# Layer 1 of a graph network: three VectorE instructions of an edge group cut into four pieces each

### What does this kernel compute?

```python
row, col = edge_index[0], edge_index[1]
edge_input = jnp.concatenate([x[row], x[col]], axis=1)
t_emb = silu(t[:, None] * Wt + bt)
h = silu(edge_input @ W1 + t_emb + b1)
edge_output = h @ W2 + b2                      # 128 columns: 64 for the source, 64 for the target
update = jnp.concatenate([edge_output[:, :d], edge_output[:, d:]], axis=0)
out = segment_sum(update, jnp.concatenate([row, col]), num_segments=n)
```

### What does the change do?

The comparison of sources, the sum of the two projections and the sum with the time embedding each cover the eight tiles of a group (128 x 1024) in one VectorE instruction before, and in four instructions over two tiles each (128 x 256) after. The semaphore is raised by the last of the four.

```diff
-                        step.up(tt(same[:, h], by_tile(src_b[:, h]), src_c[:, h].unsqueeze(2).to_broadcast([P, U1, P]), ALU.is_equal))
+
+                        for u in range(0, U1, 2):
+                            ins = tt(same[:, h, u:u + 2], by_tile(src_b[:, h])[:, u:u + 2],
+                                     src_c[:, h, u:u + 2].unsqueeze(2).to_broadcast([P, 2, P]), ALU.is_equal)
+                        step.up(ins)
...
-                        step.up(tt(rows_s[:, h], rows_s[:, h], rows_t[:, h], ALU.add))
+                        for u in range(0, W1G, 2 * H):
+                            ins = tt(rows_s[:, h, u:u + 2 * H], rows_s[:, h, u:u + 2 * H], rows_t[:, h, u:u + 2 * H], ALU.add)
+                        step.up(ins)
...
-                        tt(arg, rows_s[:, h], t_emb, ALU.add).then_inc(arg_ready, 1)
+                        for u in range(0, W1G, 2 * H):
+                            ins = tt(arg[:, u:u + 2 * H], rows_s[:, h, u:u + 2 * H], t_emb[:, u:u + 2 * H], ALU.add)
+                        ins.then_inc(arg_ready, 1)
```

### What did one profiled run look like?

The page is one execution under the profiler, slowest core; times in us unless marked ns, Lnnn a source line. Parts: engine busy times, 40 slices in busy tenths (PEclk is TensorE's granted clock), DMA queues, the critical chain, the costliest instruction groups (busy, mean ns, idle before and its releaser), DMA issues.

```text
span 26037.0 us, 137330 instructions
## 1 busy us (share of the span) xinstructions
PE 2079.0 (8%) x10124; PEld 1665.8 (6%) x10124; DVE 8897.4 (34%) x27437; ACT 931.2 (4%) x1379; POOL 18867.1 (72%) x18343
## 2 busy tenths in 40 slices
PE   2000100000100021111111200010010001001001
PEld 2000100000100021111111200010010000001001
DVE  7444122222222245555555422222223322332333
ACT  0000000000000011111111000000000000000000
POOL 2777677777677778888888577767757776776775
PEclk9999999999999975555555555555555555555555
DMA  3111222222222234444444422212212211221221
GB/s 111 49 48 48 61 78 78 69 78 78 61 52 52 52 91 100 99 99 100 99 100 100 128 55 52 52 45 52 52 38 53 52 50 48 52 52 45 53 52 42
DMA packets 1143020, 1743.19 MB, mean 67 GB/s; under 512 B 390041, under 2 KB 609059, under 8 KB 1142800
## 3 DMA queue, kind: packets, MB, share of 16 engines
q0 software_dynamic: 763520, 710.75, 15.8%
q1 hardware_dynamic: 379456, 1032.02, 11.0%
HBM read 868.05 MB, written 876.33 MB: 67 GB/s over the span
## 4 chain that ended last, share of the span: by engine, by line
POOL 65%; issue 26%; DVE 3%; PE 3%; DMA 1%; POOLq 1%; ACT 1%; DVEq 0%; SPq 0%; ACTq 0%
POOL rows L458 51%; POOL by_src L507 9%; POOL rows L493 4%; POOL agg L482 1%; DVE big L1016 1%; PE ps_main L669 1%; PE ps_out L684 1%; DMA agg<-partial,nidx 0%; PE ps_main L663 0%; PE ps_out L695 0%; PE ps_main L761 0%; DVE rows L1398 0%; PE ps_main L718 0%; ACT hT L816 0%; DVE stats L1218 0%
## 5 line engine op out<-in xcount | busy, mean ns | idle before, releaser
L458 POOL DMA_INDIRECT rows<-table,idx x14112 | 13571.7, 962 | 5160.1 <-issue 5160.1
L1128 DVE SCALAR_TENSOR_TENSOR rows<-rows,mask_g 128x64 f32<-128x64 f32 x14112 | 4027.1, 285 | 9285.0 <-DMA rows<-table,idx 7294.2
L507 POOL DMA_INDIRECT by_src<-big,add_idx x1568 | 2553.3, 1628 | 489.8 <-issue 476.4
L493 POOL DMA_INDIRECT rows<-table_s,idx x1568 | 1670.8, 1066 | 478.0 <-issue 477.0
L1123 DVE TENSOR_TENSOR rows<-rows,edge_w 128x896 f32<-128x896 f32 x336 | 367.0, 1092 | 3349.5 <-DMA rows<-table,idx 3349.5
L650 PE MATMUL ps_last<-rows,chain 128*128 128x64 f32 x18 | 6.2, 446 | 16038.3 <-DVEq L1132 16038.3
L482 POOL DMA_INDIRECT agg<-partial,nidx x882 | 858.2, 973 | 538.8 <-issue 324.5
L737 PE MATMUL ps_main<-big,own 128*128 128x128 f32 x3136 | 725.4, 425 | 4443.6 <-ACT big L864 4443.6
L650 PEld LDWEIGHTS ps_last<-rows,chain 128*128 128x128 f32 x18 | 4.6, 313 | 16039.8 <-DVEq L1132 16039.8
L737 PEld LDWEIGHTS ps_main<-big,own 128*128 128x128 f32 x3136 | 678.0, 328 | 4491.0 <-issue 4491.0
L1016 DVE TENSOR_TENSOR big<-iota_h,big 128x1792 bf16<-128x1792 bf16 x448 | 779.1, 1801 | 14.6 <-PEq L624 0.5
(11 more groups left out here) (185 smaller groups left out, 4677.0 us busy)
## 6 DMA issues: line engine op xcount, KB each, us to landing
partial<-rows SPq DMA_DIRECT2D x1008, 448.0 KB, 2.5
rows<-table,idx POOLq DMA_INDIRECT x14112, 2.4
fill_t<-zeros SPq DMA_DIRECT2D x224, 448.0 KB, 3.3
big<-sorted_src_row SPq DMA_DIRECT2D x196, 512.0 KB, 4.7
big<-fill_t SPq DMA_DIRECT2D x196, 512.0 KB, 5.7
partial<-own SPq DMA_DIRECT2D x196, 512.0 KB, 2.8
by_src<-zeros SPq DMA_DIRECT2D x112, 448.0 KB, 4.4
big<-by_src SPq DMA_DIRECT2D x112, 448.0 KB, 6.4
```

What stands on the lines that cost most here:

```text
L458: pool.indirect_dma_start(out=rows[:, s, u * F:(u + 1) * F], out_offset=None, in_=table, in_offset=bass.IndirectOffsetOnAxis(ap=idx[:, s, ...
L493: pool.indirect_dma_start(out=rows_s[:, h, u * H:(u + 1) * H], out_offset=None, in_=table_s, in_offset=bass.IndirectOffsetOnAxis(ap=idx1[: ...
L507: pool.indirect_dma_start(out=by_src[u], out_offset=bass.IndirectOffsetOnAxis(ap=add_idx[:, h, u:u + 1], axis=0), in_=merged[:, h, u * H:( ...
L1128: step.up(nc.vector.scalar_tensor_tensor(rows[:, s, u * F:(u + 1) * F], before, mask_g[:, s, u:u + 1], rows[:, s, u * F:(u + 1) * F], ALU. ...
```

### How fast was the old version?

| what | before |
|---|---|
| median of runs | 26024.21 us |
| profiled execution, its own time | 26038.86 us |
| span of that execution | 26037.0 us |
| GpSimd (POOL) busy | 18867.1 us, 72% of the span |
| VectorE (DVE) busy | 8897.4 us, 34% |
| TensorE matmul (PE) / ScalarE (ACT) busy | 8% / 4% |
| chain that ended last: POOL by_src L507 | 9% of the span |
| chain that ended last: POOL rows L493 | 4% of the span |
| VectorE's idle time before `add_idx` (L1376), from 9900 to 13700 us | 1287.6 us before 144 instructions, released by POOL |

### What happened to the run time?

Change in run time: -0.28%.

The change makes the kernel a little faster: 25984.79 us (25932.44 to 25991.24, 14 runs) against 26047.78 us (26020.37 to 26129.13, 14 runs) for the kernel before in the same sessions. The ratio is 0.9972, with a 95% interval of 0.9964 to 0.9980, so 0.2% to 0.36% less. The forecast was 25,850 us, 0.7% less.

A forecast was written before the change was run, and what follows sets the result against it. GpSimd's queue in layer 1's edge stage was taken to set the pace. Shorter waits behind VectorE would save 0.9 us in each of 196 groups, 176 us, giving 25,850 us; range 25,770 to 26,030 us.

The forecast's parts named there:

- GpSimd as the pace, VectorE off the path: Layer 1 edge stage: GpSimd issues eight gathers and eight scatter-adds per group without waiting for VectorE, which idles some 8.9 us.
- The stops and their price: Gathers and scatter-adds starting inside long VectorE instructions are delayed: 1.6 us per group, about 1.3 from the three cut.
- After the change GpSimd should wait for the end of a piece, not of the whole.: Layer 1 edge stage: pieces of 0.35 to 0.4 us; two encounters at half a piece leave 0.4 us per group.
- the forecast 176 us: Saving over layer 1's 196 edge groups at 0.9 us each from shorter waits of GpSimd, about 0.7%.
- four pieces back to back hold as one: Rival: pieces stop GpSimd as one instruction does, nothing changes, 26,020 us; chance of ending within 0.2% was 0.22.
- short multiply-adds back to back did not stop a gather: Evidence against the rivals: a gather beside eight short VectorE instructions takes 0.94 us, though they are of another kind.
- a change in VectorE's durations for free: Layer 1 edge groups: nine extra instructions may add about 1 us per group, which disappears in VectorE's idle time.

### Why was the prediction right in direction and wrong in size?

**GpSimd as the pace, VectorE off the path: right.** The edge loop took 5190.0 us before and 5125.5 us after, and in both GpSimd's own work without its stops is 4886 to 4888 us. VectorE did 99 us more work, and its idle time before `add_idx` fell from 8.9 to 7.9 us per group without being used up.

**The stops and their price: right.** The prediction put 1.3 us per group down to the three instructions. Measured before the change: 162.4 us by the comparison and 95.3 us by the first sum, together 258 us, 1.31 us in each of 196 groups. A stop is the time that was left of the VectorE instruction: over 190 gathers inside the comparison, stops and time left correlate at 1.00. The Trainium skill says this on the page "SBUF — State Buffer", sections "SBUF: two separate sides" and "Who interferes with whom": VectorE and GpSimd share a port pair to SBUF, held by an exclusive lock for the whole instruction, and a VectorE instruction with two inputs in SBUF keeps out a GpSimd instruction that reads SBUF. For the comparison and the sums the traces agree: before the change 161 us of stops on gathers where 163 us of the comparison were left, and 95 us on scatter-adds where 100 us of the first sum were left.

**The failed step: "After the change GpSimd should wait for the end of a piece, not of the whole."** With the comparison, to which 162 of the 258 us belong, it waits for the end of the fourth piece. After the change 188 scatter-adds started inside the comparison's pieces and were stopped for 163 us, with 42 us left of the pieces that they met and 153 us left of the runs of four. With the comparison alone cut, the kernel was 45 us slower (ratio 1.0017), since the run that holds GpSimd had grown from 1.2 to 1.4 us. So the comparison's share of the forecast 176 us, the larger one, never came. With the sums the step holds: the 27 starts that met the second or third piece of a cut sum, in four traces, each went on when that piece ended, after 0.19 us at most, with 0.56 to 0.88 us left of the row. Why the two differ is open: pieces of both last 0.42 us and follow each other every 0.34 us. With each piece made to wait for the one before, the comparison let GpSimd in as well, the stops fell from 304 to 96 us, and the kernel took 25,837 us, 0.65% less: nearly the forecast number, by the forecast mechanism, in another kernel. The prediction had named as a rival that four pieces back to back hold as one, and had set it aside because short multiply-adds back to back did not stop a gather. Those are another case (below). For the comparison the rival was right, but the price given for it, no change at all, was wrong, as it took the starts to fall where they fell before.

**The main cause of the measured 0.28%: the starts moved.** The comparison costs as much as before (162.4 us of stops before, 165.5 after). The stops inside the first sum, 95.3 us, are gone because the scatter-adds now start ahead of it, behind it, or so near its end that they are not stopped; other small stops grew by some 26 us, which leaves 66 us. The sums' cut did that: with only the sums cut the kernel took 25,949 us, 0.45% less than before, and only 8 of 3136 starts fell inside a sum early enough to be held. The gain does not need GpSimd to be let in between pieces: with nothing cut, and each of the three merely moved by a short instruction ahead of it, the kernel took 25,928 us, 0.47% less. The sums' pieces end 0.4 us later in a group. In the order of the two engines that follows (which GpSimd instruction meets which of VectorE's), VectorE's group begins about 0.9 us later against GpSimd's queue, the comparison meets the first scatter-add, and from the end of that stop both engines go on in step, with the next starts beside the sums and not inside them. The prediction held a change in VectorE's durations for free because VectorE idles; it is not on the path, yet it decides whom it stops.

**What stays open.** The link between the sums' end and the order was seen, not shown piece by piece. In the traces without waits between pieces the last scatter-add lands later the nearer VectorE's second sum ends ahead of it: 3.3 us after its start with 5.8 us between, 4.3 us with 3.9 us, 5.8 us with 1.9 us; and VectorE's next group starts 0.26 us after this landing. That the next group's loads, which begin after the sums, are what delays it is argued. Delaying these loads alone by some 0.3 us left everything as it was (ratio 1.0007), too small a step to settle it. Cutting the sums in the first 8 of 196 groups only gave nothing that can be told from zero (0.9991, 0.9977 to 1.0006), and cutting them in the other 188 gave 0.35%, so the order follows the durations of the groups. In that last kernel the start inside the first sum came back in the cut stretch for at most three groups in a row, and in each of those groups the cut sum let the scatter-add in after 0.00 to 0.09 us in place of some 0.50. Whether that, or the later end of the sums, makes the old order let go was not separated.

### What carries over to other kernels?

When one engine stops another for the length of an instruction, cutting it helps only if the waiting engine gets in between the pieces, and here that hung on the instruction: four pieces of the comparison back to back cost 0.2 us more and held as one, those of a sum let GpSimd in, and with a wait between all pieces the stops fell by two thirds. Before forecasting a gain from a shorter block, find in the trace a case of several such blocks in a row that is of the same kind, and see whether the waiting engine gets in between. And where two engines run in a loop with feedback, a change of some tenths of a microsecond off the path can move where they meet; ask for the sum of the stops in both traces before believing a mechanism, since the right time can come from the wrong one, and look at the few starts that do meet the instruction as well: they show how it holds, even where they are too few to move the time.

### What did the runs show of the hardware that was not expected?

A row of eight multiply-adds of 128 x 128 back to back (2.2 us, two inputs in SBUF and a scalar per partition) does not hold GpSimd: after the change 348 gathers started inside it and were stopped for 0.02 us in the mean, with 1.3 us left of the row. Whole multiply-adds of 128 x 1024 with a constant factor held it as the sums did (stops of 313 us against 304). What sets the two apart, the scalar operand, the inputs or the length, was not tried. The Trainium skill, page "SBUF — State Buffer", section "Who interferes with whom", by which any two inputs in SBUF contend, does not tell them apart.

The comparison and the sums hold GpSimd in different ways, though both read two inputs in SBUF and are of one size. Where the comparison, whole or cut, started between 0.04 us ahead of a gather or scatter-add and 0.11 us behind it, GpSimd was stopped in all of 249 cases in ten traces; where a sum did, in none of 93. The comparison also held through its pieces, and the sums did not. The comparison reads integers, and one of its inputs repeats one value along a tile; which of this matters was not tried.

The loop has several orders that keep themselves up for tens of groups, with 304 us of stops in that of the kernel before and 173 us in the one that whole but moved instructions took, and the same code can change from one to another within an execution. One of ten runs with the sums cut in the first 8 groups took 25848.51 us, 174 us below the median of that kernel; which order it kept is not known.
